# Four graph layers in one kernel: the first recurrent pass runs beside the graph convolution, the matrix preparation is spread out, and the graph attention's head moves into the fourth pass

**Trace summary.** The page is one execution under the profiler, slowest core; times in us unless marked ns, Lnnn a source line. Parts: engine busy times, 40 slices in busy tenths (PEclk is TensorE's granted clock), DMA queues, the critical chain, the costliest instruction groups (busy, mean ns, idle before and its releaser), DMA issues.

```text
span 838.4 us, 12518 instructions
## 1 busy us (share of the span) xinstructions
PE 772.9 (92%) x3878; PEld 601.3 (72%) x3878; DVE 643.2 (77%) x1664; ACT 580.4 (69%) x1209; POOL 241.7 (29%) x737
## 2 busy tenths in 40 slices
PE   5999999999999999999779999989998968999986
PEld 4788887767889999878656666656776346777774
DVE  4888785788878887777889999876885647878773
ACT  4555554897677767665479999975774837777772
POOL 5554530000000000010466565255760024242310
PEclk9999999999999999999979999999999998999999
DMA  7600000000000000000000000001000000101011
GB/s 213 165 1 1 1 1 0 1 1 0 1 1 1 1 1 1 1 0 1 0 1 2 2 1 1 1 2 51 1 1 1 0 1 1 39 26 37 27 35 42
DMA packets 21467, 13.92 MB, mean 17 GB/s; under 512 B 749, under 2 KB 19866, under 8 KB 21402
## 3 DMA queue, kind: packets, MB, share of 16 engines
q1 hardware_dynamic: 21402, 13.13, 5.6%
HBM read 8.94 MB, written 4.19 MB: 16 GB/s over the span
## 4 chain that ended last, share of the span: by engine, by line
PE 67%; ACT 12%; DVE 12%; issue 6%; POOL 1%; DMA 1%; DVEq 0%; SPq 0%; ACTq 0%; POOLq 0%
PE bank L297 11%; PE bank L299 11%; PE bank L298 11%; PE bank L697 11%; ACT scratch_f L910 5%; PE bank L518 4%; PE bank L784 4%; PE bank L715 3%; PE bank L660 3%; PE bank L664 3%; PE bank L661 3%; DVE scratch_f L1275 2%; PE bank L703 2%; ACT scratch_f L1070 1%; PE bank L741 1%
## 5 line engine op out<-in xcount | busy, mean ns | idle before, releaser
L910 ACT ACTIVATE scratch_f<-bank,lstm_bias 128x512 f32<-128x512 f32 (+1 forms) x252 | 145.2, 639 | 22.3 <-PE bank L664 15.5
L488 POOL TENSOR_TENSOR scratch_f<-col_hi,col_lo 128x512 f32<-128x512 f32 x16 | 34.9, 2184 | 320.6 <-DVE col_lo L1291 252.0
L290 ACT ACTIVATE scratch_f<-x_stream,ln_bias,ln_rstd 128x128 f32<-128x128 f32 x256 | 104.7, 483 | 26.2 <-POOL ln_bias L282 26.2
L697 PE MATMUL bank<-scratch_f 128*128 128x512 f32 (+3 forms) x256 | 95.8, 517 | 4.2 <-DVE scratch_f L1324 4.2
L297 PE MATMUL bank<-col_hi,scratch_r 128*128 128x512 f32 (+1 forms) x252 | 93.5, 371 | 4.3 <-ACT scratch_f L910 3.3
L298 PE MATMUL bank<-col_lo,scratch_r 128*128 128x512 f32 (+1 forms) x252 | 92.8, 368 | 0.0
L299 PE MATMUL bank<-col_hi,scratch_r 128*128 128x512 f32 (+1 forms) x252 | 92.8, 368 | 0.0
L297 PE MATMUL bank<-adjT_hi,scratch_r 128*128 128x512 f32 x192 | 79.5, 414 | 3.2 <-DVE col_lo L1232 2.1
L961 ACT ACTIVATE scratch_f<-scratch_f,soft_bias 128x512 f32<-128x512 f32 (+3 forms) x128 | 80.7, 634 | 0.0
L697 PEld LDWEIGHTS bank<-scratch_f 128*128 128x128 f32 x256 | 46.2, 190 | 43.9 <-issue 37.4
L298 PE MATMUL bank<-adjT_lo,scratch_r 128*128 128x512 f32 x192 | 76.1, 397 | 0.0
(11 more groups left out here) (194 smaller groups left out, 1943.4 us busy)
## 6 DMA issues: line engine op xcount, KB each, us to landing
x_stream<-in_x SPq DMA_DIRECT2D x16, 256.0 KB, 5.3
out_x<-x_stream SPq DMA_DIRECT2D x16, 256.0 KB, 2.3
adj_rows<-in_adj SPq DMA_DIRECT2D x2, 1024.0 KB, 6.3
scratch_f<-in_L_gnn_Whh SPq DMA_DIRECT2D x1, 768.0 KB, 9.6
scratch_f<-in_L_gnn_W SPq DMA_DIRECT2D x2, 128.0 KB, 2.3
scratch_f<-in_L_gnn_Wqkv SPq DMA_DIRECT2D x1, 192.0 KB, 2.6
scratch_f<-in_L_gnn_Wg SPq DMA_DIRECT2D x2, 64.0 KB, 6.0
gat_w<-in_L_gnn_W SPq DMA_DIRECT2D x1, 64.0 KB, 1.7
```

Source lines behind the costliest of these rows:

```text
L290: i = act.activation(N[:, st.ring(lag, ring), c, :], X[:, bass.ds(b, 1), c, :].rearrange("p o d -> p (o d)"), ACT.Relu, bias=nbias[:, r, c ...
L697: mm = pe.matmul(bank[7][:, t0:T], N[:, r, c, :], PT[:, c, t0:T], start=(c == 0), stop=(c == CH - 1))
L910: i = act.activation(tile_view(TG[:, k, g, :], p), tile_view(bank[4 * k + g], p), ACT.Tanh, bias=lstm_bias[:, p - 1, g:g + 1], scale=1.0 i ...
```

**Old kernel.**

| | us |
|---|---|
| time, median of 3 | 839.51 (839.3 to 841.98) |
| time of the profiled execution | 840.08 |
| its span | 838.4 |
| TensorE (PE) busy | 772.9 (92%) |
| VectorE (DVE) busy | 643.2 (77%) |
| ScalarE (ACT) busy | 580.4 (69%) |
| GpSimd (POOL) busy | 241.7 (29%) |
| chain that ended last | PE 67%, ACT 12%, DVE 12%, issue 6% |

**Reference program.**

```python
def _L0_gnn_ref(x, adj, Wg0, bg0, Wg1, bg1, Wih, Whh, bih, bhh):   # MAX_SKIP = 4
    h = relu(einsum('ts,bsh->bth', adj, x @ Wg0 + bg0))
    h = relu(einsum('ts,bsh->bth', adj, h @ Wg1 + bg1))
    for p in range(1, MAX_SKIP + 1):            # p = 1: one step, no previous state
        nw = Tv // p
        wins = h[:, :nw * p, :].reshape(Bv * nw, p, Hd)
        last = _lstm_last(Wih[p-1], Whh[p-1], bih[p-1], bhh[p-1], wins)
        h = h.at[:, arange(nw) * p + (p - 1), :].set(last.reshape(Bv, nw, Hd))
    return h
def _L1_gnn_ref(h, adj, W, a):
    Wh = einsum('bnf,fo->bno', h, W)
    e = leaky_relu((Wh @ a1)[:, :, None] + (Wh @ a2)[:, None, :])
    e = where(adj[None] == 0, -inf, e)
    return einsum('bij,bjo->bio', softmax(e), Wh)
def _L2_gnn_ref(f, A, ...):
    A_norm = A + eye(n)
    dinv = rsqrt(sum(A_norm, 0) + sum(A_norm, 1) - diagonal(A_norm))
    agg = einsum('nm,bmd->bnd', A_norm * dinv[:, None] * dinv[None, :], f)
    return batchnorm(relu(batchnorm(agg @ W1.T + b1)) @ W2.T + b2)
def _L3_gnn_ref(x, adj_mask, Wqkv, Wo):         # causal attention, adj added to the scores
    ...
```

**Change tried.**

1. Twelve of the sixteen units of the first pass (`first_unit`, `first_gates`, `first_cell`, `first_state`) are issued in steps 9 to 20 of the convolution's pipeline, one in each step, on three banks. The convolution's products give up their second banks, except the last, which gets one. The first pass's input weights are prepared a second time, early (`early`), in another place.
2. The other input and state weights are prepared in the last steps of the convolution and among the four units left.
3. The normalised matrix of the third layer is no longer made by transposing in the head of the graph attention, but on VectorE from the parts of the transposed adjacency, in twenty pieces in units of the recurrent passes (`hat_part`); the mask is among the pieces.
4. Two batches' new stream, norm, transposition and row scores are done in the last pair of the fourth pass (`AHEAD = 2`), the first with sums by matmul with the identity (`summed_rows`) in place of GpSimd's.
5. In the causal attention ScalarE's affine copy to `HT` goes from the middle of its step to the front, some VectorE operations change places, and four counts of filler matmuls (`keep_busy`) grow.

```diff
+UNITS_BESIDE = NB - MIX
+AHEAD = 2
...
+        WEh, WEl = carve(SFR, 1024, T), carve(SFR, 1536, T)
+        beside_gates = {0: carve(SF, 7680, T), 2: deg_rows, 3: carve(SF, 2560, T)}
...
+        def hat_slot(p, r, s, k):
+            at = SUB[p] + (r * p + s) * 2 + k - SUB[SKIP]
+            at = at + 12 if 0 <= at < 8 else (at + 24) // 2 if -24 <= at < 0 and at % 2 == 0 else 5 * CH
+            return divmod(at, 5) if at < 5 * CH else None
...
+        WITH_GCN = {2: range(4, 7), 3: range(7, 8), 4: range(8, 9), 5: range(9, 10), 6: range(10, 11), 7: range(11, 13),
+                    8: range(13, 15), NB + 2: range(15, 16), NB + 3: range(16, 18)}
+        EARLY, BESIDE = 14, 9
+        WITH_FIRST = {1: range(18, 20), 3: range(20, 22)}
...
 # TensorE, step of the convolution
-                    if st.from_(2, 2):
-                        pe.wait_ge(gcn_agg_split, b - 1)
+                    if st.from_(2, 1):
+                        pe.wait_ge(gcn_agg_split, b)
...
-                        mm = product(pe, bank[6][:, :], (Yh[:, r, c, :], Yl[:, r, c, :]), (Ath[:, c, :], Atl[:, c, :]),
+                        mm = product(pe, bank[3 + 2 * r][:, :], (Yh[:, r, c, :], Yl[:, r, c, :]), (Ath[:, c, :], Atl[:, c, :]),
                                      c == 0, c == CH - 1)
                     mm.then_inc(gcn_o, 1)
+                if 0 <= st.j - BESIDE < UNITS_BESIDE:
+                    first_unit(st.j - BESIDE)
+
+            def first_unit(q):
...
+                xs = (col_view(Chm, 1, q // 2, q % 2, 0), col_view(Clm, 1, q // 2, q % 2, 0))
+                w = (WEh, WEl) if q < UNITS_BESIDE else (WXh[:, 0, :], WXl[:, 0, :])
+                for g in (0, 2, 3):
+                    gs = slice(g * P, (g + 1) * P)
+                    product(pe, bank[4 * first_slot(q) + g][:, :], (w[0][:, gs], w[1][:, gs]), xs).then_inc(gate_mm, 1)
...
-            prepare(STATE_WEIGHTS)
-            pe.wait_ge(gcn_o_split, NB)
+            for pair in range(UNITS_BESIDE, NB, 2):
+                first_unit(pair)
+                first_unit(pair + 1)
+                prepare(WITH_FIRST[pair + 1 - UNITS_BESIDE])
...
 # TensorE, fourth pass
+            def summed_rows(b):
+                st = Step(b, b)
+                pe.wait_ge(ident_ready, 1)
+                pe.wait_ge(h_split, SUB[SKIP] + 2 * SKIP - 1)
+                for c in range(CH):
+                    o, cs = bank[4 * b + 1][:, c * P:(c + 1) * P], slice(c * P, (c + 1) * P)
+                    pe.matmul(o, mixed(Chm, st, 0)[:, cs], ident_r, start=True, stop=False)
+                    mm = pe.matmul(o, mixed(Clm, st, 0)[:, cs], ident_r, start=False, stop=True)
+                mm.then_inc(gat["t1"], 1)
...
 # TensorE, graph attention
             def gat_between(j):
-                if j == 0:
-                    keep_busy(13, 3)
-                    prepare(A_HAT)
-                    keep_busy(8, 3)
...
+            pe.wait_ge(all_gates, SUB[SKIP + 1] - 1)
+            for b in range(AHEAD):
+                rows_to_col(Step(b + 1, b + 1), gat, 1)
+                row_scores(Step(b + 1, b + 1))
             pe.wait_ge(all_gates, SUB[SKIP + 1])
-            pipeline(pe, 8, 4, 4, gat_step, gat_between)
+            pipeline(pe, 8, 4, 4, gat_step, gat_between, first=AHEAD)
             pipeline(pe, 6, 2, 4, l2_step, first=7)
-            keep_busy(22, 7)
+            keep_busy(28, 7)
...
 # ScalarE, causal attention
             def att_step(st):
+                if st.has(0):
+                    b = st.b(0)
+                    if st.from_(0, 1):
+                        act.wait_ge(att["t1"], b)
+                    act.activation(HT, o_kept(b), ACT.Identity, bias=bbi[:, 2:3], scale=bsc[:, 2:3]).then_inc(att["col"], 1)
                 if st.has(4):
                     for c in range(3):
                         exp_row(st, 4, c, att)
...
-                if st.has(0):
-                    b = st.b(0)
-                    if st.from_(0, 1):
-                        act.wait_ge(att["t1"], b)
-                    act.activation(HT, o_kept(b), ACT.Identity, bias=bbi[:, 2:3], scale=bsc[:, 2:3]).then_inc(att["col"], 1)
...
 # VectorE
+            def first_cell(q):
+                dve.wait_ge(cell_gates, q + 1)
+                dve.scalar_tensor_tensor(out=first_gate(q, 2), in0=first_gate(q, 0), scalar=1.0, in1=first_gate(q, 2),
+                                         op0=ALU.add, op1=ALU.mult).then_inc(cell_new, 1)
...
+            def hat_part(slot):
...
+                if part == 0:
...
+                    dve.tensor_tensor(w, Ath[:, c, :].bitcast(F32), Atl[:, c, :].bitcast(F32),
+                                      ALU.add).then_inc(hat_sum, 1)
...
             def lstm_pair(p, r, following):
...
+                        if last_pair(p, r) and s == 0 and k == 1:
+                            new_stream(1, 5)
+                        if last_pair(p, r) and s == 1 and k == 0:
+                            ln_stats(dve, Step(1, 1), 0, 1)
                         if p > 1:
+                            hat_part(hat_slot(p, r, s, k))
                             h_value(p, r, s, k)
...
+                            if p == SKIP and following and s == p - 1 and k == 1:
+                                new_stream(0, 1)
+                            if last_pair(p, r) and s == 0 and k == 1:
+                                ln_stats(dve, Step(0, 0), 0, 1)
```

More of the change, by code:

```diff
@@ L150, in program @@
         SRF = sb("scratch_r_words", [P, 8192])
+        with nc.sbuf_tensor("scratch_f_r", [P, 9728], F32R) as SFR:
+            pass
         SF = sb("scratch_f", [P, 9728])
@@ L387, in lstm_loop @@
         def lstm_loop(eng, body):
-            for p in range(1, SKIP + 1):
+            for p in range(2, SKIP + 1):
                 R_ = lstm_units(p)[2]
@@ L526, in prepare @@
                         pe.wait_ge(prep_done, CH)
[L527 to L530, removed]
+                    if 7 <= g <= EARLY:
+                        pe.wait_ge(prep_done, g)
+                    if g > INPUT_WEIGHTS[1]:
+                        pe.wait_ge(prep_done, g - 1)
                     if g == STATE_WEIGHTS[0]:
-                        pe.wait_ge(prep_done, INPUT_WEIGHTS[1] + 1)
+                        pe.wait_ge(gcn_o_split, NB)
                     if kind == "vec":
@@ L591, in gcn_step @@
                             pe.wait_ge(prep_done, c + 1)
-                        mm = product(pe, bank[r][:, :], (Hh[:, r, c, :], Hl[:, r, c, :]), (Ath[:, c, :], Atl[:, c, :]),
+                        mm = product(pe, bank[0][:, :], (Hh[:, r, c, :], Hl[:, r, c, :]), (Ath[:, c, :], Atl[:, c, :]),
                                      c == 0, c == CH - 1)
@@ L599, in gcn_step @@
                         pe.wait_ge(gcn_w_ready, 1)
-                    if st.from_(3, 2):
-                        pe.wait_ge(gcn_z_sum, b - 1)
-                    product(pe, bank[2 + r][:, :], (gcn_wh[:, 0, :], gcn_wl[:, 0, :]),
+                    if st.from_(3, 1):
+                        pe.wait_ge(gcn_z_sum, b)
+                    product(pe, bank[1][:, :], (gcn_wh[:, 0, :], gcn_wl[:, 0, :]),
                             (Gh[:, r, :], Gl[:, r, :])).then_inc(gcn_z, 1)
@@ L606, in gcn_step @@
                     pe.wait_ge(gcn_z_split, b + 1)
-                    if st.from_(4, 2):
-                        pe.wait_ge(gcn_y_sum, b - 1)
+                    if st.from_(4, 1):
+                        pe.wait_ge(gcn_y_sum, b)
                     for c in range(CH):
                         cs = slice(c * P, (c + 1) * P)
-                        mm = product(pe, bank[4 + r][:, cs], (Zh[:, r, cs], Zl[:, r, cs]),
+                        mm = product(pe, bank[2][:, cs], (Zh[:, r, cs], Zl[:, r, cs]),
                                      (gcn_wh[:, 1, :], gcn_wl[:, 1, :]))
@@ L650, in lstm_pair @@
                             gs = slice(g * P, (g + 1) * P)
+                            if last_pair(p, r) and s == 1 and g == 1:
+                                pe.wait_ge(gat["x_new"], k + 1)
                             mm = product(pe, o, (WXh[:, p - 1, gs], WXl[:, p - 1, gs]), xs, True, s == 0)
@@ L726, in gat_step @@
                     probs_t(st, gat, 1)
-                if st.has(1):
+                if st.has(1) and st.from_(1, AHEAD):
                     rows_to_col(st, gat, 1)
@@ L733, in gat_step, with row_scores @@
                     probs_t(st, gat, 3)
[L734 to L741, removed]
+                if st.has(1) and st.from_(1, AHEAD):
+                    row_scores(st)
+            def row_scores(st):
+                b, r = st.b(1), st.ring(1, 2)
+                pe.wait_ge(gat["nt"], b + 1)
+                if st.from_(1, 2):
+                    pe.wait_ge(gat["u"], 4 * b - 4)
+                pe.matmul(bank[2 + r][:, :], gat_v2[:, :], NT, start=True, stop=True).then_inc(gat["proj"], 1)
             def l2_step(st):
@@ L745, in l2_step @@
                     b, r = st.b(3), st.ring(3, 2)
```

(147 more changed lines are left out.)

149 lines of the change are left out of this document (91 added, 58 removed).

**After the run.** Run time went down by 0.77%.

| | before | after |
|---|---|---|
| time, median, us | 841.64 (839.3 to 841.98, 5 runs) | 833.39 (832.57 to 835.82, 5 runs) |
| ratio | | 0.9923, 95% interval 0.9903 to 0.9943 |
| span of the profiled execution, us | 838.4 | 831.2 |
| first state product of the second pass starts, us | 198.30 | 206.28 |
| last state of the fourth pass split, us | 409.6 | 420.0 |

The change made the kernel faster, by 0.8% and not by the 2.4% that was forecast. The medians differ by 8.2 us and the two traces by 7.2; the five times of the kernel before are 2.7 us apart, so differences of a us or two between medians say little. The milestones tell where the gain is: at 438 us the changed kernel is 0.5 us ahead, at 645 us 0.2. What the new head of the graph attention gives, the stretch before it had lost. The gain comes after 645 us.

What follows compares the result with a forecast made beforehand. TensorE was taken to bound the convolution, ScalarE the first recurrent pass, and TensorE to wait for ScalarE in the last attention. The sum was 839.5 - 8 - 7 - 4 - 1 = 819.5 us; predicted 819, 8 in 10 between 809 and 830.

Steps and rivals of the forecast that it cites:

- Units beside the convolution: Convolution and first recurrent pass: twelve units moved beside the convolution, with gains in its drain, make the kernel 8 us less.
- the extra preparation: Convolution and first pass: preparing weights additionally costs about 1.5 us, set against the gains there.
- The waits at the end: Convolution's drain and before the first pass: four times about 1 us and some 2.5 us of TensorE waits get filled.
- 3.9 us from the rate at which TensorE starts matmuls: First recurrent pass: 108 matmuls of the moved units, at 0.227 instead of 0.263 us each, save 3.9 us.
- The graph attention's head: Between the last state's split and the first weighted sum: work leaving this stretch puts the sum 10 us earlier; net 7.
- The price in the passes: Recurrent passes: small matmuls, VectorE work in the last pair and the normalised matrix cost about 3 us together.
- The causal attention: Last attention: ScalarE's affine copy at the front removes 0.6 us waits per batch; at most 9 us, counted as 4.
- The fillers: More filler matmuls may give 1 us.
- The way to a slower kernel: Single-bank convolution stalls, 1 us in each of twelve steps, plus VectorE's insertions: 40 us lost against 20 gained, near 858 us.
- Its other half: Third and fourth passes: VectorE's insertions lengthen the state's chain by 0.7 us in each of some forty units.

**Why the prediction was wrong.**

The direction was right, the size was not: 819 us was forecast, in a range from 809 to 830, and 833.39 measured. The main cause of the measured outcome is that the moved recurrent units and the moved attention head cancel each other, so that only the reordering and the fillers of the causal attention are left. With that part alone, put on the kernel before, the kernel took 832.36 us, as fast as the whole change.

**Units beside the convolution: forecast 8 us less, measured 8.0 us more.** This is the step that failed. The prediction added up what twelve units of the first recurrent pass, and some waits at the convolution's end, would save when these units run beside the convolution. The first state product of the second pass starts at 206.28 us instead of 198.30. With the first two faults below mended it started at 196.72, so they make up 9.6 of the 16 us between forecast and measurement; the other 6.4 are the third. Three things were missed.

- *Two preparation groups in one step and in one bank.* To have the early weights ready in step 9, the change packs four groups, all in PSUM bank 7, into steps 7 and 8. TensorE waits 2.46 and 2.73 us for VectorE, which reaches the copies only at the end of its list for the step, and behind each wait some eight matmuls run at 1.2 GHz (a granted clock of 0.50), 0.43 instead of 0.23 us apart. With the second groups in bank 6 the kernel took 826.48 us and the product started 8.5 us earlier, 7.7 of them through the edit. The prediction counted the extra preparation as 1.5 us of work and did not ask which bank it waits for.
- *A loop through GpSimd.* The layer norm is applied one step earlier from step 9 on. That closes a loop of VectorE's statistics, GpSimd's scale (5.4 us) and ScalarE's copies, of 10.63 us where TensorE needs 9.7. With the norm left at its lag of one step the kernel took 830.07 us. GpSimd was also slower there than in the convolution of the kernel before, 5.4 us for the scale against 4.3. One of its 128x4 products took 0.65 us instead of 0.20, beside a VectorE subtraction of two SBUF tensors:

  ```profile
  120.25 0.69 DVE L1370 TENSOR_TENSOR col_lo<-scratch_f,col_hi 128x512 fp32r<-128x512 f32 x1
  120.35 0.65 POOL L287 TENSOR_TENSOR ln_quarter<-ln_diff,quarter_d 128x4 f32<-128x4 f32 x1
  ```

  The Trainium skill's "GPSIMD Engine Reference", section 8, Key points, says that GpSimd shares its SBUF interfaces with VectorE and contends with instructions that have two SBUF inputs; these rows agree. The loop is not the reason: with the norm at its lag of one step the product took 0.65 us too, and the scale 5.0.
- *The waits at the end were oversized, and new ones took their place.* The prediction took four waits of about 1 us in the drain (the convolution's last steps) and 2.5 us ahead of the pass, beside 3.9 us from the rate at which TensorE starts matmuls; less the 1.5 us of preparation that is 8.9, which it took as 8. The trace of before has 6.4 us of waits in the whole front: the four are 3.1 us, no other stands ahead of the pass, and the start rate already holds the rest (3.3 us for ScalarE). The changed kernel waits 2.7 us at the same place, before its last four units. With both faults above mended the kernel took 824.16 us, and its front was ahead by 1.6 us, not 8; in that run some eight matmuls at 1.2 GHz followed the wait of 2.7 us. What the waits at the end would cost in another order was not tried.

**The graph attention's head: right.** Forecast were 10 us less from the last split state to the first weighted sum, since matrix transposes, masks and two batches' norms leave that stretch; 10.9 were measured (28.8 to 17.9 us). The price in the passes was put at 3 us, and from the first state product to the last split it is 2.4 us (211.3 to 213.7). From the last split to the first weighted sum the three runs of the changed kernel with edits in its front take 17.0 to 19.1 us, and the kernel before with the causal attention's part alone takes 30.1. The head was not run alone.

**The causal attention: right in size.** TensorE waited 0.6 us per batch for ScalarE's copy, 9 us in all at most; 4 were counted, because exponentials would come later for the copy. From the first weighted sum to the last it is 4.1 us less (122.5 to 118.4). But what keeps the rest is another engine: the wait of 6.9 us for ScalarE is gone, and one of 2.8 us for VectorE stands in its place, at the split of the projected rows. That the size was hit is in part luck. The fillers gave more than the 1 us forecast: the batch-normed layer's 64 products take 28.88 us instead of 30.57, since the granted clock from 640 to 660 us is 1.00 and not 0.91. The stretch from there to the first weighted sum is 1.1 us shorter in this trace, which other runs do not confirm: with the same fillers it took 30.8 us in two traces and 32.3 in three, against 31.9 in the kernel before.

The measured terms add up: +8.0 + 2.4 - 10.9 = -0.5 us at the first weighted sum of the graph attention, then 0.25 us lost up to the second half of the batch-normed layer, and -1.7 - 1.1 - 4.1 behind it: together -7.1, against a span that is 7.2 us shorter.

The way to a slower kernel that the prediction named, stalls of the single banks in the convolution, is not what happened: with the loop gone the steps take TensorE's own 9.73 us with single banks. Its other half, VectorE's insertions in some forty units at 0.7 us each, would have cost 28 us; the passes are 2.4 us longer. (Its 40 us lost against 20 gained make 859.5 us, not 858.)

**What to carry to other kernels.**

When work moves under an engine that is busy throughout, check what must be ready for it earlier: here the early preparation, two groups a step in one bank, cost 7.7 us, more than the 6.4 us of waits that the moved work could have filled, and a second bank gave it back. A stage that is pulled one step forward can close a loop through a slow side engine, so follow the in-order lists of all engines around one step and compare the sum with the busiest engine's time. Waits that are visible in a rate (matmuls started per window) must not be counted once more as waits.

**What was not expected of the hardware.**

A wait of 2.46 or 2.73 us in an otherwise full TensorE stream was followed by a stretch at 1.2 GHz (some eight starts 0.43 us apart), so that each wait cost about 4 us; waits of 1.5 us at 178.92 and of 0.9 us at 203.26 us were not, with starts 0.23 us apart behind them. A wait of 2.7 us before the last units (186.80 us) was followed by the slow stretch in the runs with the norm at its old lag, and not in the others, at the same wait. The stretch at the start of the causal attention varied too between kernels with identical code there: 30.8 us at a granted clock of 0.94, or 32.3 at 0.84 or 0.89. Why the clock fell in one case and not in the other stays open.
